# Attention scores from two float32r parts in two row halves of the array, with maxima over two banks and values in two halves

**Profile.** The page is one execution under the profiler, slowest core; times in us unless marked ns, Lnnn a source line. Parts: engine busy times, 40 slices in busy tenths (PEclk is TensorE's granted clock), DMA queues, the critical chain, the costliest instruction groups (busy, mean ns, idle before and its releaser), DMA issues.

```text
span 335.1 us, 5763 instructions
## 1 busy us (share of the span) xinstructions
PE 315.1 (94%) x1775; PEld 148.5 (44%) x1775; DVE 240.3 (72%) x541; ACT 171.1 (51%) x312; POOL 97.8 (29%) x107
## 2 busy tenths in 40 slices
PE   8899998999999999999999999999997799999991
PEld 4344332322232322332332333225363689999990
DVE  6696999889899899889989989873758603322331
ACT  1124346776786777777777687677620032211110
POOL 5206499174999100000000000000103742322231
PEclk9999999999999999999999999999999999999998
DMA  7748418886153554154145133310304149110100
GB/s 229 254 113 271 104 44 221 281 250 184 61 173 118 180 170 136 38 167 147 52 141 170 50 120 126 94 36 1 127 0 141 50 129 304 53 46 31 33 26 26
DMA packets 27820, 41.01 MB, mean 122 GB/s; under 512 B 3301, under 2 KB 22725, under 8 KB 27674
## 3 DMA queue, kind: packets, MB, share of 16 engines
q1 hardware_dynamic: 25642, 33.44, 31.8%
q0 software_dynamic: 2160, 7.35, 7.4%
HBM read 29.88 MB, written 11.18 MB: 123 GB/s over the span
## 4 chain that ended last, share of the span: by engine, by line
PE 82%; DVE 8%; issue 3%; POOL 3%; DMA 2%; ACT 1%; POOLq 0%; DVEq 0%; ACTq 0%
PE bank L1079 18%; PE bank L1086 17%; PE bank L1072 14%; PE bank L1343 9%; PE bank L1358 8%; DVE sb_negmax L724 4%; PE bank L998 3%; PE bank L1096 2%; DMA sb_qx<-sb_shift_rows 2%; PE bank L1014 1%; PE bank L1304 1%; PE bank L1020 1%; PE bank L1006 1%; PE bank L1110 1%; POOL routed_scratch L486 1%
## 5 line engine op out<-in xcount | busy, mean ns | idle before, releaser
L724 DVE TENSOR_REDUCE sb_negmax<-bank 128x1 f32<-128x512 f32 x256 | 159.8, 679 | 17.5 <-PE bank L1072 17.1
L585 ACT ACTIVATE sb_probs<-bank 128x512 f32<-128x512 f32 x256 | 139.0, 595 | 48.6 <-PE bank L1079 46.1
L1079 PE MATMUL bank<-sb_qx,sb_kx 98*128 98x512 bf16 x256 | 96.9, 385 | 2.1 <-ACT sb_probs L585 1.0
L1072 PE MATMUL bank<-sb_kx,sb_qx 96*128 96x512 bf16 x256 | 85.7, 379 | 0.5 <-DVE sb_negmax L724 0.2
L1079 PEld LDWEIGHTS bank<-sb_qx,sb_kx 98*128 98x128 bf16 x256 | 24.3, 97 | 103.3 <-ACT sb_probs L585 92.3
L1086 PE MATMUL bank<-sb_probs,sb_vs 128*9 128x512 f32 x512 | 67.3, 594 | 0.0
L477 POOL TENSOR_TENSOR sb_rstd<-sb_rstd,sb_minus_half 128x4 f32<-128x4 f32 x2 | 2.1, 1028 | 143.9 <-DVE sb_rstd L662 143.9
L1072 PEld LDWEIGHTS bank<-sb_kx,sb_qx 96*128 96x128 bf16 x256 | 24.7, 98 | 21.3 <-DVE sb_negmax L724 4.4
L623 ACT ACTIVATE sb_qx<-bank 128x512 f32<-128x512 f32 x16 | 9.6, 597 | 41.1 <-PE bank L1343 41.1
L1343 PE MATMUL bank<-sb_attn,sb_experts 128*128 128x128 f32 x256 | 29.8, 275 | 0.6 <-DVE sb_attn L923 0.6
L1343 PEld LDWEIGHTS bank<-sb_attn,sb_experts 128*128 128x128 f32 x256 | 29.5, 192 | 1.0 <-issue 0.7
(11 more groups left out here) (150 smaller groups left out, 279.9 us busy)
## 6 DMA issues: line engine op xcount, KB each, us to landing
sb_experts<-w_in SPq DMA_DIRECT2D x16, 1024.0 KB, 5.5
sb_qx<-qx_scratch SPq DMA_DIRECT2D x16, 288.0 KB
qx_scratch<-sb_experts POOLq DMA_DIRECT2D x3, 576.0 KB, 4.9
sb_kx<-kx_scratch SPq DMA_DIRECT2D x16, 72.0 KB
qx_scratch<-sb_experts SPq DMA_DIRECT2D x1, 1152.0 KB, 6.6
qx_scratch<-sb_experts POOLq DMA_DIRECT2D x1, 1152.0 KB, 8.8
routed_scratch<-sb_zeros_row POOLq DMA_DIRECT2D x1, 1040.0 KB, 6.0
sb_probs<-routed_scratch SPq DMA_DIRECT2D x8, 130.0 KB, 2.2
```

The source lines that it names most:

```text
L585: nc.scalar.activation(probs[:, j % 2, i, :], exp_bank[i % 2][:], ACT.Exp, scale=SCALE).then_inc(exp_done, 1)
L724: nc.vector.tensor_reduce(negmax[:, buf, col:col + 1], max_bank[i][:], AX_X, ALU.max, negate=True).then_inc(max_done, 1)
L1072: nc.tensor.matmul(max_bank[i][:], qx[0:SHIFT_ROW, slot, i, j * P:(j + 1) * P], kx[0:SHIFT_ROW, slot, :], start=True, stop=True).then_inc( ...
L1079: nc.tensor.matmul(exp_bank[i % 2][:], kx[0:BROWS, slot, j * P:(j + 1) * P], qx[0:BROWS, slot, i, :], start=True, stop=True).then_inc(b_do ...
```

**Starting point.**

| what | value |
|---|---|
| median of the runs | 338.24 us (337.43 to 339.15) |
| span of the profiled execution | 335.1 us |
| TensorE matmul busy | 315.1 us, 94% |
| VectorE busy | 240.3 us, 72% |
| ScalarE busy | 171.1 us, 51% |
| GpSimd busy | 97.8 us, 29% |
| TensorE in the chain that ended last | 82% of the span |
| TensorE busy from 140 to 160 us | 19.97 of 20 us |
| granted TensorE clock | 1.00 up to 300 us |

**Computes.**

```python
Q, K = _rope(Q, K)                     # 2 batches, 512 tokens, head size 8
K = jnp.repeat(K, G, axis=1)
V = jnp.repeat(V, G, axis=1)
scores = jnp.einsum('bhqd,bhkd->bhqk', Q, K) / np.sqrt(HD).astype(np.float32)
w = jax.nn.softmax(scores, axis=-1)
attn = jnp.einsum('bhqk,bhkd->bhqd', w, V)
```

**Change tried.** Queries and keys are split into two parts that are rounded to float32r (`PARTS = 2`), so four products make 32 rows, and with one zero row and two shift rows 35. The tiles are f32, twice: a slot holds two heads, one in partitions 0 to 34 and one in 64 to 98, and the keys are loaded into both halves. A max score is now two matmuls, one in each half, into the two banks of a pair; one VectorE operation takes the maxima of both banks. The exponential scores of heads 0 and 2 use the first half, those of 1 and 3 the second. The values of a step are done for 256 queries and then for the other 256, with other matmuls in between. The loads of a group and of its shift rows become two each. Some constants move into memory that is free early, and the zero rows are cleared in four smaller pieces.

```diff
-    PARTS = 3
+    PARTS = 2
     COMBOS = PARTS * PARTS
     ROWS = COMBOS * HD
-    SHIFT_ROW = 96
-    BROWS = SHIFT_ROW + 2
+    ZERO_ROW = ROWS
+    SHIFT_ROW = ZERO_ROW + 1
+    BROWS = SHIFT_ROW + PARTS
+    HALVES = 2
+    PAIRS = G // HALVES
+    BASE = [P // HALVES * h for h in range(HALVES)]
...
-        bank = [ctx.enter_context(nc.psum_tensor(f"bank{i}", [P, 512], F32)) for i in range(8)]
-        max_bank, exp_bank, o_bank, tr_bank = bank[0:4], bank[4:6], bank[6], bank[7]
+        max_pair = [ctx.enter_context(nc.psum_tensor(f"max_pair{i}", [P, HALVES, 512], F32)) for i in range(PAIRS)]
...
             def load_group(g, u):
-                sp.dma_start(kx[0:ROWS, u, :], kx_dram[g]).then_inc(qk_in[u], 16)
-                sp.dma_start(qx[0:ROWS, u, :, :],
-                             qx_dram[bass.ds(g * G, G)].rearrange("i r t -> r i t")).then_inc(qk_in[u], 16)
+                for h in range(HALVES):
+                    sp.dma_start(kx[BASE[h]:BASE[h] + ROWS, u, :], kx_dram[g]).then_inc(qk_in[u], 16)
+                    sp.dma_start(qx[BASE[h]:BASE[h] + ROWS, u, :, :],
+                                 qx_dram[bass.ds(g * G, G)].rearrange("(i h) r t -> h r i t", h=HALVES)[h]
+                                 ).then_inc(qk_in[u], 16)
...
             def rope_split(n):
...
-                link(nc.vector.tensor_tensor(sum_w, sum_w, turned_w, ALU.add))
-                nc.vector.tensor_copy(part[0:r, 0, :], sum_w).then_inc(split_by_dve, 1)
+                link(nc.vector.tensor_tensor(lo, lo, turned_w, ALU.add))
+                nc.vector.tensor_copy(hi.bitcast(F32R), lo).then_inc(split_by_dve, 1)
                 dve.wait_ge(split_by_dve, PARTS * n + 1)
-                link(nc.vector.tensor_tensor(sum_w, sum_w, part[0:r, 0, :], ALU.subtract))
-                nc.vector.tensor_copy(part[0:r, 1, :], sum_w).then_inc(split_by_dve, 1)
-                dve.wait_ge(split_by_dve, PARTS * n + 2)
-                nc.vector.tensor_tensor(part[0:r, 2, :], sum_w, part[0:r, 1, :],
-                                        ALU.subtract).then_inc(split_by_dve, 1)
+                nc.vector.tensor_tensor(lo, lo, hi, ALU.subtract).then_inc(split_by_dve, 1)
...
-            def take_max(count, buf, col, i):
+            def take_max(count, buf, j, i):
                 dve.wait_ge(a_done, count)
-                nc.vector.tensor_reduce(negmax[:, buf, col:col + 1], max_bank[i][:], AX_X, ALU.max,
+                nc.vector.tensor_reduce(negmax[:, buf, :, i, j], max_pair[i][:], AX_X, ALU.max,
                                         negate=True).then_inc(max_done, 1)
...
-                nc.tensor.matmul(max_bank[i][:], qx[0:SHIFT_ROW, slot, i, j * P:(j + 1) * P],
-                                 kx[0:SHIFT_ROW, slot, :], start=True, stop=True).then_inc(a_done, 1)
+                for h in range(HALVES):
+                    rows_h = slice(BASE[h], BASE[h] + SHIFT_ROW)
+                    last = nc.tensor.matmul(max_pair[i][:, h, :],
+                                            qx[rows_h, slot, i, j * P:(j + 1) * P].bitcast(F32R),
+                                            kx[rows_h, slot, :].bitcast(F32R), start=True, stop=True)
+                last.then_inc(a_done, 1)
 
             def exp_scores(slot, j, i, free):
 
                 if free is not None:
                     pe.wait_ge(exp_done, free)
-                nc.tensor.matmul(exp_bank[i % 2][:], kx[0:BROWS, slot, j * P:(j + 1) * P],
-                                 qx[0:BROWS, slot, i, :], start=True, stop=True).then_inc(b_done, 1)
-
-            def values(steps, slot, j):
-
-                pe.wait_ge(exp_done, 4 * steps)
+                rows_h = slice(BASE[i % HALVES], BASE[i % HALVES] + BROWS)
+                nc.tensor.matmul(exp_bank[i % 2][:], kx[rows_h, slot, j * P:(j + 1) * P].bitcast(F32R),
+                                 qx[rows_h, slot, i // HALVES, :].bitcast(F32R),
+                                 start=True, stop=True).then_inc(b_done, 1)
+
+            def values(steps, slot, j, half):
+
+                if half == 0:
+                    pe.wait_ge(exp_done, 4 * steps)
+                cols = slice(half * T // 2, (half + 1) * T // 2)
                 for i in range(G):
-                    last = nc.tensor.matmul(o_bank[32 * i:32 * i + HD + 1, :], vs[:, slot, j, :],
-                                            probs[:, j % 2, i, :], start=(j == 0), stop=(j == TB - 1))
-                last.then_inc(pv_done, 1)
+                    last = nc.tensor.matmul(o_bank[32 * i:32 * i + HD + 1, cols], vs[:, slot, j, :],
+                                            probs[:, j % 2, i, cols], start=(j == 0 and half == 0),
+                                            stop=(j == TB - 1), skip_group_check=True)
+                if half == 1:
+                    last.then_inc(pv_done, 1)
...
+                    if j == 0:
+                        pe.wait_ge(shift_in[slot], 16 * HALVES * (it + (1 + v) // 4 + 1))
+                    for_exp(0)
                     for_max(0)
-                    for_max(1)
-                    if j == 0:
-                        pe.wait_ge(shift_in[slot], 16 * (it + (1 + v) // 4 + 1))
-                    for_exp(0)
-                    for_max(2)
                     for_exp(1)
...
-                    if j > 0:
-                        values(4 * g + j, slot, j - 1)
-                    elif not first:
-                        values(4 * g, v % SLOTS, TB - 1)
+                    for_values(0)
                     for_exp(2)
-                    for_max(3)
+                    for_max(1)
                     for_exp(3)
+                    for_values(1)
```

More of the change, by code:

```diff
@@ L6 @@
 F32 = mybir.dt.float32
+F32R = mybir.dt.float32r
 BF16 = mybir.dt.bfloat16
@@ L60, in sem @@
             return ctx.enter_context(nc.semaphore(name))
-        bank = [ctx.enter_context(nc.psum_tensor(f"bank{i}", [P, 512], F32)) for i in range(8)]
-        max_bank, exp_bank, o_bank, tr_bank = bank[0:4], bank[4:6], bank[6], bank[7]
+        max_pair = [ctx.enter_context(nc.psum_tensor(f"max_pair{i}", [P, HALVES, 512], F32)) for i in range(PAIRS)]
+        bank = [max_pair[i // HALVES][:, i % HALVES, :] for i in range(PAIRS * HALVES)]
+        bank += [ctx.enter_context(nc.psum_tensor(f"bank{i}", [P, 512], F32)) for i in range(4, 8)]
+        exp_bank, o_bank, tr_bank = bank[4:6], bank[6], bank[7]
         B_TILES = -(-(HKV + HQ) * HD // P)
@@ L81, in adaln_attention_moe_kernel @@
         pbuf = sb("probs", [P, 2 * G * T], F32)
-        qx = sb("qx", [P, SLOTS, G, T], BF16)
-        kx = sb("kx", [P, SLOTS, T], BF16)
+        attn_at = -(-nc.sbuf_base // 32) * 32
+        qx_words, kx_words = SLOTS * PAIRS * T, SLOTS * T
+        sb("qk_arena", [P, qx_words + kx_words], F32)
+        qx = nc.alloc_sbuf_tensor_at("sb_qx", [P, SLOTS, PAIRS, T], F32, offset=attn_at)
+        kx = nc.alloc_sbuf_tensor_at("sb_kx", [P, SLOTS, T], F32, offset=attn_at + 4 * qx_words)
+        late = nc.alloc_sbuf_tensor_at("sb_late", [P, qx_words + kx_words], F32, offset=attn_at)
         xres = sb("x", [P, NT, D], F32)
@@ L109, in adaln_attention_moe_kernel @@
         minus_half = sb("minus_half", [P, NT], F32)
-        negmax = sb("negmax", [P, 2, G * TB], F32)
-        negparts = sb("negparts", [P, 2, G * TB], BF16)
-        shift_rows = sb("shift_rows", [2 * G * TB, 2, P], BF16)
+        negmax = sb("negmax", [P, 2, HALVES, PAIRS, TB], F32)
+        negparts = sb("negparts", [P, HALVES, PARTS, PAIRS, TB], F32)
+        shift_rows = sb("shift_rows", [PARTS * G * TB, 2, P], F32)
         rden = sb("rden", [P, TB, G], F32)
@@ L120, in adaln_attention_moe_kernel @@
         ga_bo = sb("ga_bo", [P, B, D], F32)
-        zeros_row = sb("zeros_row", [P, D + TAGS], F32)
+        zeros_row = wbuf[:, 2 * E * CHUNK - (D + TAGS):]
         token_of = sb("token_of", [P, E], I32)
@@ L137, in adaln_attention_moe_kernel @@
         at[0] = 8 * CHUNK
-        b0_words = [[early(T) for _ in range(3)] for _ in range(3)]
-        b0_parts = [early(PARTS * T // 2).bitcast(BF16).rearrange("p (a t) -> p a t", a=PARTS)
-                    for _ in range(3)]
+        b0_words = [[early(T) for _ in range(2)] for _ in range(3)]
+        b0_parts = [early(PARTS * T).rearrange("p (a t) -> p a t", a=PARTS) for _ in range(3)]
         assert at[0] >= 9 * CHUNK
-        b1_words = [[early(T) for _ in range(3)] for _ in range(3)]
-        b1_parts = [early(PARTS * T // 2).bitcast(BF16).rearrange("p (a t) -> p a t", a=PARTS)
-                    for _ in range(3)]
+        b1_words = [[early(T) for _ in range(2)] for _ in range(3)]
+        b1_parts = [early(PARTS * T).rearrange("p (a t) -> p a t", a=PARTS) for _ in range(3)]
         cos_sb, sin_sb, rot_sb = early(T), early(T), early(P)
         mod_pair = early(4 * D)[0:B]
+        wo_sb = early(DC * D).rearrange("p (c n) -> p c n", c=DC)
+        bo_sb, bv_sb = early(D), early(HKV * HD)
+        early_end = at[0]
```

(126 more changed lines are left out.)

22 lines of the change are left out of this document (10 added, 12 removed).

**Estimate beforehand.** TensorE was taken to bound the attention loop, with VectorE the limit after the change: 17 us saved over some 15 groups plus a microsecond at the start, 338.2 - 18 = 320 us, stated as 321 us, range 309 to 340.

**After the run.** The edit cost 33.7% of the run time.

The changed kernel takes 455.33 us (four runs, 448.68 to 457.89) against 338.19 us before; the ratio is 1.3368, with a 95% interval of 1.3263 to 1.3474. It is slower by about 117 us.

A forecast was written before the change was run, and what follows sets the result against it.

The forecast's parts named there:

- The price of every matmul: Attention loop, TensorE: a step costs 0.98 us for values plus 0.215 us per score matmul, 2.70 us before, 2.27 us after.
- The named way to lose: Attention loop: float32r matmul takes 0.43 us for 512 columns, step at least 3.56 us, about 370 us; slower overall 0.16.
- The two halves at the same time: Attention loop: four max scores on two array halves cost 0.43 us a step if overlapped; otherwise 330 us or so.
- TensorE bounds the kernel: Attention loop: transposes of successive groups stand 12.16 us apart, and the chain of waits between is TensorE almost alone.
- the forecast 1.15 us per group: Attention loop: a group was expected to take 11.0 us, 1.15 us less than before.
- Values in halves: Attention loop: splitting the values lets exponential scores reach ScalarE sooner; its sixteen exponentials need 8.7 us a group.
- The maxima: VectorE, attention loop: becomes the limit; sixteen maxima of 10.0 us a group become eight of 1.13 us, 9.1 us.
- The start: Before the attention loop: the shorter split into two parts takes a further microsecond off.
- the expected 17 us: Attention loop: the total saving forecast over some 15 groups, at 1.15 us less per group.

**Why the prediction was wrong.**

It said 321 us, from TensorE's shorter work in a group, and a chance of 0.79 for faster. It came to 455.33 us.

**The price of every matmul: the step that failed.** The sum took 0.215 us for a score matmul and 0.98 us for a step's values from rows of the kernel before, where the granted clock was 1.00, and carried them over to score matmuls of about a third of the rows without asking whether the clock would stay. The change brought the clock down to 0.50 for the whole attention loop, so half of a step's values took 0.97 us, a group 19.75 instead of 12.16 us, and 98 us of the loss lie in thirteen groups. The main cause is shown by one constant: with 62 and 64 rows in place of 33 and 35, filled with zeros, everything else as it was, the mean clock rose from 0.66 to 0.96 and the time fell from 455.3 to 365.0 us; with 46 and 48 rows it was 425.1 us. So 90 of the 117 us came with the few rows. The Trainium skill, "TensorE: Matmul & The Clock Gate", Part 1, says that the clock has a default lower level that activity of the array releases. The two levels are in this trace, 0.50 and 1.00. TensorE's share of busy time in the profile does not tell them apart: after the change 18.80 of 20 us were recorded busy at 0.50, and 18.30 to 18.84 of 20 us at 1.00 (from 80 to 220 us) in the kernel with 62 and 64 rows and the second half of the last values moved ahead. Why the clock goes with the rows is open.

**The named way to lose.** It was that a float32r matmul streams 512 columns in 0.43 us. That isn't so at full clock: a pair of max scores, one in each half, adds 0.24 us to the chain. At half clock a pair did add 0.43 us, but there the values doubled too (0.97 us for half of a step's), and a step took 4.26 us, not the 3.56 us of that rival. The time landed on the slow side for a reason that the prediction didn't name.

**The two halves at the same time.** This was right. At half clock two exponential and two max scores take 0.72 + 0.43 = 1.15 us of the chain, while four in a row, at twice 0.215 us each, would take 1.72 us. The Trainium skill, "TensorEngine Tiling (Array Packing)", Key Properties, says that different tiles can work in parallel, and the trace agrees.

**"TensorE bounds the kernel."** Half of it was missed. In the kernel before with its bf16 scores cut to 33 and 34 rows, which then stood in two halves and ran side by side, a group at full clock took 12.27 us, as long as the 12.16 us before, with TensorE busy for 17.80 instead of 19.97 of 20 us. Behind TensorE stood a loop of hand-overs of the same length: values, third exponential score, two exponentials on ScalarE, second exponential score of the next step, values. So shorter work on TensorE alone couldn't bring the forecast 1.15 us per group in that order of matmuls. With float32r scores over 62 and 64 rows and the values of a step in one piece, the loop even took 3.08 us, against about 2.9 us for a step before. One piece in it is the weight load ahead of a score matmul, 0.18 us in float32r at full clock against 0.10 us in bf16, which follows the values. The Trainium skill, "TensorE: Matmul & The Clock Gate", section Weight-path perf modes, says that the fast weight load isn't used when the input is FP32. It doesn't name float32r; the 0.18 us here is close to the 0.19 us of an f32 weight load of 128 columns in the kernel before.

**Values in halves.** The prediction was right that the exponential scores come sooner: at 62 and 64 rows a group was 13.25 us with halves, 13.59 us with whole values in every step, and 12.30 us with halves and both of them early in one step of four. It did not see the cost at the group's end. The second half of a group's last values stands behind the fourth exponential score, so the copy of the finished values waited 1.17 us on ScalarE, and the exponentials behind it held up TensorE for 1.21 us. Moving that half ahead in one step of four, at 62 rows, took the time from 365.0 to 346.9 us.

**The maxima.** One operation over two banks was put at 1.13 us and measured 1.22 us; two over one bank had cost 2 x 0.624 = 1.25 us. Of the forecast gain of 0.9 us per group 0.2 us is left; the price of the added elements had come from another operation, over 256 elements (424 ns). VectorE didn't become the limit either: in the fastest of the changed kernels, with 62 and 64 rows and both halves early in one step, it is busy for 10.83 us of a group of 12.30 us.

**The start.** A microsecond less was forecast for the start, and it became longer. In that fastest kernel, where the loop's clock is full, the first group's transposes still end up 5.6 us later than before (67.74 against 62.13 us). The trace shows one source. The changed kernel clears a zero row on GpSimd between the two batches' norms, and VectorE's first normalisation runs beside it (start, duration, engine and line):

```profile
8.64 4.64 DVE L683 TENSOR_SCALAR sb_probs<-sb_x,sb_meanvar,sb_rstd 128x256 f32<-128x256 f32 x4 [1.24 <-POOL sb_rstd L416]
8.66 3.50 POOL L419 MEMSET sb_qx<- 1x4096 f32 x1
12.37 2.29 PE L1004 MATMUL max_pair<-sb_ident,sb_probs 128*128 128x128 f32 x8 [2.79 <-DVE sb_probs L683]
```

In the kernel before, the same four operations took 1.38 us with no memset beside them, and the transposes 1.73 us:

```profile
8.89 1.38 DVE L667 TENSOR_SCALAR sb_probs<-sb_x,sb_meanvar,sb_rstd 128x256 f32<-128x256 f32 x4 [1.24 <-POOL sb_rstd L399]
9.36 1.73 PE L991 MATMUL bank<-sb_ident,sb_probs 128*128 128x128 f32 x8
```

TensorE stood idle for 2.79 us, and from 12 to 16 us its clock was 0.50. This source is read from the trace and wasn't undone in a run.

What is left: with full clock and the wait at the group's end gone the change is at 346.9 us, still 2.6% slower than before. A group is 12.30 against 12.16 us and the start 5.6 us longer; nothing of the expected 17 us remains. The trace says where the relief of TensorE went: in one group of this kernel (178.89 to 191.19 us) it is busy for 11.46 us, against 12.14 us of a group before (136.44 to 148.60 us). But it now stands idle for 0.53 us, waiting for ScalarE behind the copy of the finished values, and for 0.31 us, waiting for VectorE's last maximum of a group (1.23 us, now over two banks) and its split, ahead of the transpose of the maxima:

```profile
182.44 0.28 PE L1114 MATMUL bank<-sb_ident,sb_negparts 128*32 128x128 f32 x1 [0.31 <-DVE sb_negparts L748]
190.20 0.49 PE L1097 MATMUL bank<-sb_qx,sb_kx 64*128 64x512 f32 x1 [0.53 <-ACT sb_probs L602]
```

No run removed these two waits.

**What to carry to other kernels.**

A matmul's duration from a profile holds for the clock at which it was recorded: before a change makes matmuls shorter in rows, ask whether the granted clock will stay, and look at the clock line first when the result comes. Where an engine looks 100% busy, also add up the loop of hand-overs around it; if it has the same length, relief of the engine alone brings nothing. When work is split so that its first part comes sooner, look for the consumer that waits for its last part.

**What the runs showed of the hardware that was not expected.**

- The granted clock went with the number of rows that the score matmuls occupied, even where the added rows hold zeros: mean clock 0.66 with 33 and 35 rows, 0.77 with 46 and 48, 0.96 with 62 and 64, all with the same matmuls and columns.
- Two matmuls of ones over all rows and columns added to each step left the clock at 0.50 in the loop and cost 138 us (593.3 against 455.3 us). Each cost 1.25 us of the chain and not 0.43 us: with it in between, the exponential scores no longer ran beside max scores.
- bf16 scores over 33 and 34 rows lost the clock at about 50 us and got it back at about 124 us. What decided that is open.
- One GpSimd memset over a single partition with 4,096 elements took 3.50 us, as long as that over 32 partitions before, and while it ran, four VectorE operations took 4.64 us in place of 1.38 us.
